# Two-element folds for small VectorE additions, reciprocals in a PSUM bank, and a three-bank rotation for query projections

### What does this kernel compute?

```python
# x: 2 x 512 x 128, all float32
y    = shared_mlp(x) + sum_of_top2_experts(x)              # gated MLPs, 128 -> 512 -> 128
q, k, v = y @ Wq, y @ Wk, y @ Wv                           # 16 heads of 64
def feats(data, is_query):
    dash = (data * 64**-0.25) @ proj.T                     # 64 features per head
    diag = sum(data**2) * 64**-0.5 / 2
    mx   = max(dash, axis=-1) if is_query else max(dash)   # per row and head, or one number
    return (exp(dash - diag - mx) + 1e-6) / 8
qf, kf = feats(q, True), feats(k, False)
den  = einsum('bnhm,bhm->bnh', qf, sum(kf, axis=1))
attn = einsum('bnhm,bhmd->bnhd', qf, einsum('bnhm,bnhd->bhmd', kf, v)) / den
o1   = layernorm(y + attn @ Wo)
x    = x + layernorm(o1 + elu(o1 @ W1 + b1) @ W2 + b2)
# then, with a gated linear map c2 of x, eight experts with GELU:
x    = x + sum_e coef[e] * (gelu(c2(x) @ w1[e]) @ w2[e])   # eight experts, two used per token
```

### Which lines change?

The two small additions of VectorE (maximum plus sum of squares, denominator plus a constant term) become reductions over pairs: both summands are written side by side into one tile, whose last axis has two elements. The term that is added to each denominator is worked out through a PSUM bank and written to all four tiles of a batch. The reciprocals of the first five tiles are written to that PSUM bank (bank 3, `scratch`) and read from there. Since that bank is taken, query projections rotate over banks 0 to 2. All four lists of steps have a new order; the longest runs of it are cut here.

```diff
@@ lists of steps, cut
-        fold_m 0, c_in 17-18, fold_m 1, c_in 19-21, y_tok 0, ... c_out 21-23, k_proj 2-5, fold_m 3, k_proj 6-7, q_proj 0, k_max 0,
-        q_proj 1, k_max 1, q_proj 2, y_tok 1, q_proj 3-4, ks 0, g 0, q_tr 0, kvo 0, q_tr 1, attn 0-1, q_tr 2, q_proj 5,
-        q_tr 3, attn 2-3, ks 1, g 1, ln_norm 0, w1 0-3, q_proj 6, w2 0-3, q_proj 7, ln_norm 1, q_tr 4, c2 0, f_in 0,
+        ... k_proj 0, y_tok 0, k_proj 1, fold_m 2-3, k_proj 2-7, q_proj 0,
+        k_max 0, y_tok 1, k_max 1, q_proj 1-3, ks 0, g 0, kvo 0, q_tr 0, q_proj 4, q_tr 1, attn 0-1, q_tr 2, q_proj 5,
+        q_tr 3, attn 2, ks 1, attn 3, g 1, ln_norm 0, w1 0-3, w2 0-3, q_proj 6-7, ln_norm 1, q_tr 4, c2 0, f_in 0-1,
     "scalar": """
-        exp_table 0, router 0, w_split 0-1, c_in 0-3, w_split 2, c_in 4-6, w_split 3, ...
-        k_proj 2-5, fold_m 3, k_proj 6-7, q_proj 0-1, k_exp 0-1, q_proj 2, k_exp 2-3, q_proj 3, q_exp 0-1, g 0, q_exp 2,
+        router 0, w_split 0-1, c_in 0-4, w_split 2, c_in 5, w_split 3, ...
+        k_proj 0, w_split 12-13, y 1, k_proj 1, exp_table 0,
+        fold_m 2-3, k_proj 2-7, q_proj 0, k_exp 0-2, q_proj 1, k_exp 3, q_proj 2-3, k_exp 4, q_exp 0, k_exp 5-7, g 0,
     "vector": """
-        router 0, x_split 0, route 0, w_split 0, c_in 0-3, x_split 1, ...
-        k_proj 0-4, fold_m 2, k_proj 5, fold_m 3, k_proj 6-7, k_max 0-1, q_proj 0, k_max 2, q_proj 1, y_tok 1, c2_acc 7,
-        q_proj 2-3, ks 0, q_den 0-2, attn_sum 0, q_den 3, attn_sum 1, q_proj 4, attn_sum 2-3, ks 1, ln_stat 0, q_den 4,
-        ln_norm 0, ln_out 0, q_proj 5, w1 0-3, elu 0-3, q_proj 6, enc_sum 0, ln_stat 1, ln_norm 1, w_split 14, ln_out 1,
+        router 0, x_split 0, w_split 0, route 0, c_in 0, x_split 1, ...
+        y_tok 0, k_proj 1, fold_m 2-3, k_proj 2-7, k_max 0-2, c2_acc 7, q_proj 0, y_tok 1, q_proj 1-3, ks 0, q_den 0-3,
+        attn_sum 0-1, q_proj 4-5, ks 1, attn_sum 2-3, ln_stat 0, q_den 4, ln_norm 0, ln_out 0, w1 0-1, elu 0, w1 2,
+        elu 1, w1 3, elu 2-3, enc_sum 0, ln_stat 1, q_proj 6, ln_norm 1, w_split 14, ln_out 1, w_split 15, c2 0,
@@ tiles
-        qmx = sb("qmx", [P, NT, H])
-        qdiag = sb("qdiag", [P, NT, H])
+        qpair = sb("qpair", [P, NT, H, 2])
-        cks = sb("cks", [P, H])
-        den = sb("den", [P, NT, H])
+        dpair = sb("dpair", [P, NT, H, 2])
@@ helpers
+        QRING = 3
+        scratch = bank[3]
+        EARLY_DEN = TPB + 1
+        def proj_bank(h, dd):
+            return bank[(2 * (h - NH) + dd) % QRING] if h >= NH else bank[2 * (h % 2) + dd]
+        def ring_before(job):
+            if job < QRING:
+                return ((s_sq, NH - 1), (s_kdd, NH - 1), (s_sq, NH))[job]
+            h, dd = divmod(job - QRING, 2)
+            return (s_qc, h + 1) if dd else (s_sq, NH + h + 1)
+        def den_out(i):
+            return scratch[:, (i + 1) * H:(i + 2) * H] if i < EARLY_DEN else rden[:, i, :]
@@ GpSimd q_exp
-                        pool.wait_ge(s_den, 2 * (i - 1))
+                        pool.wait_ge(s_den, 2 * (i - 1) - 1)
@@ ScalarE q_proj
-                        fn(sq[:, h % 3, :], bank[2 * u][:, :], ACT.Square, ...).then_inc(s_sq, 1)
+                        fn(sq[:, h % 3, :], proj_bank(h, 0)[:, :], ACT.Square, ...).then_inc(s_sq, 1)
-                            fn(qf[...], bank[2 * u + 1][:, :], ACT.Copy).then_inc(s_qc, 1)
+                            fn(qf[...], proj_bank(h, 1)[:, :], ACT.Copy).then_inc(s_qc, 1)
@@ TensorE q_proj: each job waits for the bank used three jobs before
+                        if q:
+                            pe.wait_ge(*ring_before(2 * (h - NH)))
+                        mm3(proj_bank(h, 0)[:, :], ...).then_inc(s_pj, 1)
+                        if q:
+                            pe.wait_ge(*ring_before(2 * (h - NH) + 1))
+                        mm3(proj_bank(h, 1)[:, :], ...).then_inc(s_dd, 1)
@@ VectorE q_proj
-                        v.tensor_tensor(qmd[:, i, hsl], qmx[:, i, hsl], qdiag[:, i, hsl], ALU.add).then_inc(s_qmd, 1)
+                        v.tensor_reduce(qmd[:, i, hsl], qpair[:, i, hsl, :], AX_X, ALU.add).then_inc(s_qmd, 1)
@@ VectorE ks
-                    v.tensor_reduce(cks[:, :], heads(ksB[:, :]), AX_X, ALU.add).then_inc(s_cks, 1)
+                    v.tensor_reduce(scratch[:, 0:H], heads(ksB[:, :]), AX_X, ALU.add).then_inc(s_cks, 1)
-                    v.tensor_scalar(cks[:, :], cks[:, :], EPS_KERN, None, ALU.mult).then_inc(s_cks, 1)
+                    v.tensor_scalar(dpair[:, i * TPB:(i + 1) * TPB, :, 1], scratch[:, 0:H].rearrange(...).broadcast_to([P, TPB, H]),
+                                    EPS_KERN, None, ALU.mult).then_inc(s_cks, 1)
@@ VectorE q_den
-                    v.tensor_tensor(den[:, i, :], den[:, i, :], cks[:, :], ALU.add).then_inc(s_den, 1)
+                    v.tensor_reduce(rden[:, i, :], dpair[:, i, :, :], AX_X, ALU.add).then_inc(s_den, 1)
-                    v.reciprocal(rden[:, i, :], den[:, i, :]).then_inc(s_rden, 1)
+                    v.reciprocal(den_out(i), rden[:, i, :]).then_inc(s_rden, 1)
-                    v.scalar_tensor_tensor(out=q, in0=q, scalar=EPS_KERN, in1=per_head(rden[:, i, :], H), ...)
+                    v.scalar_tensor_tensor(out=q, in0=q, scalar=EPS_KERN, in1=per_head(den_out(i), H), ...)
```

More of the change, by code:

```diff
@@ L77 @@
     "tensor": """
-        c_in 0-3, c_out 0-3, c_in 4-5, c_out 4, c_in 6-9, c_out 5-6, fold_vo 0-1, c_in 10, fold_vo 2-3, c_out 7-10,
-        c_in 11-15, c_out 11-13, c_in 16, c_out 14-16, fold_m 0, c_in 17-18, fold_m 1, c_in 19-21, y_tok 0, c_out 17-18,
-        c_in 22-23, c_out 19-20, fold_m 2, k_proj 0-1, c_out 21-23, k_proj 2-5, fold_m 3, k_proj 6-7, q_proj 0, k_max 0,
-        q_proj 1, k_max 1, q_proj 2, y_tok 1, q_proj 3-4, ks 0, g 0, q_tr 0, kvo 0, q_tr 1, attn 0-1, q_tr 2, q_proj 5,
@@ L87 @@
-        f_in 29-30, f_out 26-27, f_in 31, f_out 28, ln_norm 3, f_out 29-31""",
-    "scalar": """
-        exp_table 0, router 0, w_split 0-1, c_in 0-3, w_split 2, c_in 4-6, w_split 3, c_in 7-8, fold_vo 0-1, c_in 9-10,
-        w_split 4-6, fold_vo 2, c_in 11-12, fold_vo 3, c_in 13, w_split 7, c_in 14-17, w_split 8, c_in 18, fold_m 0,
-        w_split 9-10, c_in 19, y 0, fold_m 1, c_in 20-22, w_split 11, c_in 23, w_split 12-13, k_proj 0-1, fold_m 2, y 1,
-        k_proj 2-5, fold_m 3, k_proj 6-7, q_proj 0-1, k_exp 0-1, q_proj 2, k_exp 2-3, q_proj 3, q_exp 0-1, g 0, q_exp 2,
[L93 to L97, removed]
@@ L98 @@
-    "vector": """
-        router 0, x_split 0, route 0, w_split 0, c_in 0-3, x_split 1, c_in 4-8, c2_acc 0-1, c_in 9, x_bias 0, c_in 10,
-        c2_acc 2, c_in 11-16, c2_acc 3-4, c_in 17-19, fold_m 0, c2_acc 5-6, fold_m 1, y_tok 0, c_in 20-23, moe_coef 0,
-        k_proj 0-4, fold_m 2, k_proj 5, fold_m 3, k_proj 6-7, k_max 0-1, q_proj 0, k_max 2, q_proj 1, y_tok 1, c2_acc 7,
-        q_proj 2-3, ks 0, q_den 0-2, attn_sum 0, q_den 3, attn_sum 1, q_proj 4, attn_sum 2-3, ks 1, ln_stat 0, q_den 4,
-        ln_norm 0, ln_out 0, q_proj 5, w1 0-3, elu 0-3, q_proj 6, enc_sum 0, ln_stat 1, ln_norm 1, w_split 14, ln_out 1,
-        w_split 15, c2 0, q_proj 7, q_den 5, w_split 16, q_den 6-7, f_base 0, f_sum 0, attn_sum 4, f_sum 1, attn_sum 5,
-        w_split 17-18, attn_sum 6-7, ln_stat 2, ln_norm 2, f_sum 2-3, w_split 19, ln_out 2, w_split 20, f_sum 4, w1 4-7,
-        w_split 21, elu 4-7, f_sum 5, enc_sum 1, ln_stat 3, ln_norm 3, ln_out 3, f_sum 6-7""",
+        c_in 0-1, c_out 0, c_in 2-6, c_out 1-6, c_in 7-11, fold_vo 0, c_out 7-10, fold_vo 1, c_out 11, fold_vo 2-3,
@@ new lines @@
+        c_in 12-14, c_out 12, fold_m 0-1, c_in 15-16, c_out 13-14, c_in 17-19, c_out 15, c_in 20, c_out 16-18,
+        c_in 21-22, c_out 19, c_in 23, c_out 20-23, k_proj 0, y_tok 0, k_proj 1, fold_m 2-3, k_proj 2-7, q_proj 0,
+        k_max 0, y_tok 1, k_max 1, q_proj 1-3, ks 0, g 0, kvo 0, q_tr 0, q_proj 4, q_tr 1, attn 0-1, q_tr 2, q_proj 5,
+        q_tr 3, attn 2, ks 1, attn 3, g 1, ln_norm 0, w1 0-3, w2 0-3, q_proj 6-7, ln_norm 1, q_tr 4, c2 0, f_in 0-1,
+        kvo 1, f_in 2-3, f_out 0, f_in 4-5, f_out 1-3, f_in 6, f_out 4, f_in 7, attn 4, f_out 5, q_tr 5, f_out 6,
@@ new lines @@
+        q_tr 6, f_in 8, attn 5, q_tr 7, f_in 9-10, attn 6-7, f_in 11, f_out 7-8, f_in 12, f_out 9, f_in 13-14,
+        ln_norm 2, f_out 10-12, w1 4-5, f_in 15, f_out 13, f_in 16, w1 6-7, f_in 17, f_out 14, f_in 18, f_out 15-16,
+        f_in 19, f_out 17, f_in 20-21, f_out 18, f_in 22, f_out 19-21, w2 4-6, f_in 23, w2 7, f_out 22, f_in 24-25,
+        f_out 23, f_in 26, f_out 24-25, f_in 27-28, ln_norm 3, f_in 29, f_out 26, f_in 30-31, f_out 27-31""",
+    "scalar": """
+        router 0, w_split 0-1, c_in 0-4, w_split 2, c_in 5, w_split 3, c_in 6-9, fold_vo 0, c_in 10, w_split 4, c_in 11,
+        w_split 5, fold_vo 1-2, c_in 12, fold_vo 3, c_in 13-14, w_split 6-7, c_in 15, fold_m 0, c_in 16, w_split 8-9,
+        fold_m 1, c_in 17-21, w_split 10-11, c_in 22, y 0, c_in 23, k_proj 0, w_split 12-13, y 1, k_proj 1, exp_table 0,
```

(64 more changed lines are left out.)

### Where does the old version spend its time?

One profiled execution on the slowest core, in us unless ns is written; L12 is line 12 of the kernel. 1 busy time (PEld: TensorE's weight loads), 2 busy tenths in 40 slices (PEclk: granted clock), 3 DMA queues, 4 the chain that ended last, 5 costly groups with the idle time before them and its releaser, 6 DMA issues.

```text
span 247.4 us, 3133 instructions
## 1 busy us (share of the span) xinstructions
PE 227.0 (92%) x1011; PEld 157.6 (64%) x1011; DVE 164.2 (66%) x310; ACT 126.4 (51%) x206; POOL 99.0 (40%) x74
## 2 busy tenths in 40 slices
PE   3899999999999999789689898967999999999993
PEld 0467676668686888564379644943777667555851
DVE  2563362326595997999999998977947244826735
ACT  3523163228434446990398244758197235257630
POOL 2220541205428756898877767135512002400010
PEclk9999999999999999999999999995699999999999
DMA  5499945210010000000350016500001020100002
GB/s 154 146 200 219 340 160 170 85 42 5 0 45 0 0 3 0 0 0 0 127 216 5 0 32 203 180 0 3 0 0 42 3 85 0 42 3 1 0 0 85
DMA packets 16672, 16.06 MB, mean 65 GB/s; under 512 B 1272, under 2 KB 13048, under 8 KB 16528
## 3 DMA queue, kind: packets, MB, share of 16 engines
q1 hardware_dynamic: 16656, 15.86, 22.1%
HBM read 15.32 MB, written 0.54 MB: 64 GB/s over the span
## 4 chain that ended last, share of the span: by engine, by line
PE 78%; DVE 16%; issue 2%; DMA 1%; POOL 1%; SPq 0%; POOLq 0%
PE bank L686 13%; PE bank L687 12%; PE bank L688 12%; PE bank L869 11%; PE bank L723 8%; PE bank L823 6%; PE bank L692 4%; PE bank L788 3%; DVE qdiag L981 2%; DVE qmx L979 2%; DVE qmd L983 2%; PE bank L733 2%; PE bank L844 1%; PE bank L804 1%; PE bank L743 1%
## 5 line engine op out<-in xcount | busy, mean ns | idle before, releaser
L686 PE MATMUL bank<-xy,wring 128*128 128x512 f32 x78 | 39.8, 510 | 2.6 <-issue 1.7
L581 ACT ACTIVATE qf<-bank 128x512 f32<-128x512 f32 x40 | 24.0, 603 | 30.2 <-PE bank L688 29.6
L526 POOL TENSOR_TENSOR wring<-fbuf,wring 128x512 fp32r<-128x512 f32 x13 | 16.7, 1299 | 46.1 <-ACT wring L581 46.1
L581 ACT ACTIVATE hs<-bank 128x512 f32<-128x512 f32 x32 | 18.9, 598 | 30.9 <-PE bank L688 23.8
L687 PE MATMUL bank<-xy,wring 128*128 128x512 f32 x78 | 31.7, 406 | 0.0
L688 PE MATMUL bank<-xy,wring 128*128 128x512 f32 x78 | 31.5, 404 | 0.0
L869 PE MATMUL bank<-hs,dring 128*128 128x512 f32 x64 | 30.2, 592 | 0.0
L686 PE MATMUL bank<-wring,xy 128*128 128x512 f32 x64 | 26.5, 414 | 2.6 <-ACT qf L581 2.6
L581 ACT ACTIVATE sq<-bank 128x512 f32<-128x512 f32 x32 | 19.2, 601 | 15.0 <-PE bank L688 14.7
L559 POOL TENSOR_TENSOR prod<-qf,ksB 128x1024 f32<-128x1024 f32 x8 | 19.8, 2486 | 15.3 <-ACT qf L581 15.0
L920 DVE SCALAR_TENSOR_TENSOR hs<-bank,rt_w,qf 128x512 f32<-128x512 f32 x16 | 11.9, 749 | 20.8 <-PE bank L688 15.5
(11 more groups left out here) (129 smaller groups left out, 434.3 us busy)
## 6 DMA issues: line engine op xcount, KB each, us to landing
dring<-in_moe_w SPq DMA_DIRECT2D x8, 256.0 KB, 2.6
kf<-ce_scratch SPq DMA_DIRECT2D x1, 2048.0 KB, 8.9
kf<-in_moe_w SPq DMA_DIRECT2D x8, 256.0 KB, 4.7
fbuf<-in_skill_gate SPq DMA_DIRECT2D x4, 256.0 KB, 7.4
fbuf<-in_skill_up SPq DMA_DIRECT2D x4, 256.0 KB, 7.1
dring<-in_skill_down SPq DMA_DIRECT2D x4, 256.0 KB, 5.5
xT<-in_xT SPq DMA_DIRECT2D x2, 256.0 KB, 3.4
kf<-in_wvT SPq DMA_DIRECT2D x1, 512.0 KB, 5.6
```

Of the source, the lines that this page charges most:

```text
L526: g.tensor_tensor(block(key, 1), arrival(i)[0], block(key, 0).bitcast(F32), ALU.subtract).then_inc(s_w, 1)
L581: return nc.scalar.activation(out, in_, f, **k)
L686: mm(out, lhs(1), rhs(0), start=start, stop=False)
```

### How long did it take before?

| what | value |
|---|---|
| median of three runs | 247.2 us |
| the profiled execution, its own time | 249.15 us |
| its span in the profile | 247.4 us |
| TensorE matmul busy | 227.0 us (92%) |
| VectorE busy | 164.2 us (66%) |
| ScalarE busy | 126.4 us (51%) |
| GpSimd busy | 99.0 us (40%) |
| TensorE busy, 105 to 121 us | 14.60 of 16 us |
| TensorE busy, 121 to 142 us | 17.64 of 21 us |
| GpSimd busy, 105 to 121 us | 14.73 of 16 us |
| granted TensorE clock, 0 to 166 us | 1.00 |
| granted TensorE clock, 166 to 172 us | 0.57 |
| granted TensorE clock, 172 to 200 us | 0.91 |
| share of the chain that ended last | PE 78%, DVE 16% |

### What did the forecast say?

The prediction took TensorE, 92% busy, to set the end, so only its idle time could come back. Its terms: 247.2 - 3.5 - 1.5 - 1 + 0.5 = 241.7 us, range 236.5 to 246.5 us.

### Did it help?

Faster: a run takes 2.8% less time than it did.

The changed kernel takes 241.32 us (median of four runs, 241.15 to 241.44), the kernel before 248.44 us in the same comparison; the ratio is 0.9715, 95% interval 0.964 to 0.979. The profiled execution of the changed kernel took 241.15 us, its span is 239.4 us at a mean granted clock of 0.999; before, the span was 247.4 us at 0.979. The spans differ by 8.0 us.

What follows compares the result with a forecast made beforehand.

Steps and rivals of the forecast that it cites:

- That the long additions wait for GpSimd, and reductions do not: VectorE's chain, about 104 to 127 us: small additions wait for GpSimd; as reductions they fall to about 0.17 to 0.25 us.
- 11.3 us less on VectorE: Three groups of small VectorE additions: 16 x 0.28 + 8 x 0.6 + 2 x 1.0 = 11.3 us removed.
- That PSUM reciprocals keep the scaling from inheriting the wait: Normalisation on line 1007, already at its plain 1.2 us: reciprocals read from PSUM should keep the wait off it.
- TensorE's waits of 1.52 and 1.05 us in the query projections: TensorE idle time in the query projections, counted among the waits behind VectorE's chain that could come back.
- 3.5 us back before 127 us: TensorE idle time before 127 us, in query projections and for normalised tiles: 3.5 us expected back.
- 1.5 us back between the second key products and the second layer norm: TensorE idle time after 127 us, including 2.25 us for the layer norm at 165.60 us: 1.5 us expected back.
- 1 us back from the clock: Granted clock fell to 0.57 just after idle time near 165 us; a shorter gap may give 1 us back.
- 0.5 us lost to three banks: Query projections: three banks instead of four tie TensorE closer to ScalarE, which also holds key exponentials; 0.5 us lost.
- the two terms for waits: TensorE idle time expected back: 3.5 us before 127 us and 1.5 us after it.
- The way to the other side: Three-bank rotation and new order leave TensorE waiting for ScalarE copies at lower clock: 2 us loss, 249 us; slower 0.06.

Runs made afterwards that it cites:

- the folds alone: The kernel before, old order, four banks, nothing in PSUM, with the two small additions as reductions over pairs: 244.94 us, ratio 0.989.
- Four other kernels with the new order: Kernel before with new order: 254.22 us; with pair reductions too: 247.56 us. Changed kernel with additions put back: 250.70 us; with reciprocals in SBUF: 244.17 us.
- the gap filled to 0.56 us: The kernel before with two extra 128x512 float32 matmuls in TensorE's idle gap ahead of the second layer norm's transposes: 246.92 us, ratio 0.9955.

### Why was the prediction right, and which of its terms were off?

I had forecast 241.7 us, range 236.5 to 246.5, and 57% for faster by over 2%. Measured: 241.32 us against 248.44 us, ratio 0.9715.

The main cause is that VectorE's small instructions and scalings in the softmax and denominator chain no longer wait for GpSimd to finish an instruction. It takes both halves of the change. With the two additions put back alone the kernel took 250.70 us, 9.4 us more; in the trace 4.9 us of this are idle time of TensorE, 3.4 us lost clock, and the remaining 1.2 us lie ahead of the first query addition. With the reciprocals put back into SBUF alone it took 244.17 us, 2.9 us more at the same full clock. The additions went from 446 and 834 ns to 170 and 186 ns, and the scaling behind them stayed at 1221 ns for the five early tiles. VectorE still waits for GpSimd's products, as data: 7.0 us in all, 4.8 us before.

Of the 8.0 us between the two profiled spans, the clock behind the second layer norm's transposes is the largest part, 3.7 us. The stretch from TensorE's small transpose for the maximum over the key features (96.59 us before; called the key maximum below) to these transposes, in which the chain lies, gave 2.5 us, and the part ahead of it 1.8 us.

- **That the long additions wait for GpSimd, and reductions do not: right.** In the trace before, two of the small instructions end within 0.1 us of the end of a GpSimd multiplication (118.89 against about 118.83 us, 121.20 against 121.16 us), while a reduction between them kept its 1.22 us. The exclusive port lock of the Trainium skill ("SBUF — State Buffer", "SBUF: two separate sides") fits all of these rows.
- **11.3 us less on VectorE: right.** It was 11.8 us in the three groups.
- **That PSUM reciprocals keep the scaling from inheriting the wait: right, and worth more than I said.** I had given it no term of its own. With the folds alone, in the old order, the scaling rose from 1225 to 1718 ns, and the stretch from the key maximum to the second layer norm's transposes was only 0.8 us shorter than before. With the reciprocals back in SBUF it was 2.5 us longer than in the changed kernel.
- **That TensorE's waits of 1.52 and 1.05 us in the query projections belong to the VectorE chain: wrong.** With the folds alone they stayed at 1.51 and 1.05 us. Both end at a ScalarE copy, which came behind two key exponentials (2.19 us from 101.58 us, 2.20 us from 105.58 us), and the additions ahead of the one that starts at 107.75 us were all short (0.17 us). In the changed kernel these projections still wait 2.1 us in all.
- **3.5 us back before 127 us: too much.** TensorE's idle time up to there fell from 5.5 to 3.1 us, 0.4 us of it in the query projections and 2.0 us around the denominators. With the wait of 0.88 us at 142 us, which also went, the work up to the key products of the second batch came out 3.5 us shorter, counted from the key maximum (96.59 to 142.14 us before, 94.79 to 136.82 us after).
- **A term that was missing: 1.8 us at the start.** The new order splits the first weight ahead of the routing arithmetic, and the first matmul on split operands starts at 7.87 us instead of 9.42 us. The diff showed it and I left it out of the sum. The key maximum comes at 94.79 us instead of 96.59 us. Four other kernels with the new order had it at 95.45 to 95.95 us, so the order does not explain 0.7 to 1.2 us of the 1.8; what does stays open.
- **1.5 us back between the second key products and the second layer norm: wrong.** The wait for the layer norm did fall, from 2.25 to 1.39 us. But the stretch grew from 142.14 to 165.60 (23.5 us) to 136.82 to 161.34 (24.5 us). The new order puts the last query projections behind the second feed-forward matmuls, so that TensorE waits 1.20 us for ELU values where it had projections to do.
- **1 us back from the clock: mis-sized.** It was 3.7 us in the profiled executions, less in the median ones, as the kernel before was profiled at a mean clock of 0.979 and had 0.986 in its median run. The profile before had granted 0.57 from 166 to 172 us and 0.91 from 172 to 200 us, which is 6 x 0.43 + 28 x 0.09 = 5.1 us of lost clock; I counted a fifth of it. The same work behind the second layer norm's transposes took 81.8 us before and 78.1 us after. It took 77.9 us with the folds alone in the old order, at a clock of 1.00, so the new order has no share in it.
- **0.5 us lost to three banks: right.** In the new order the query projections wait 1.69 us in all with four banks and 2.15 us with three.

In spans the sum is 1.8 + 3.5 - 1.1 + 3.7, which is the 8.0 us but for rounding. The forecast's 5.5 us met the time partly by luck: the two terms for waits were too high, the clock and the start too low, and the forecast went from a median of 247.2 us where the kernel before came out at 248.4 us in the comparison.

The way to the other side that I had named, a new order that leaves TensorE waiting at a lower clock, is real: the new order alone, without the folds and the PSUM bank, took 254.22 us. But the longest wait there, 4.67 us, came from VectorE's scaling (3.03 and 3.30 us), not from ScalarE and three banks.

Two things stay open. No run had the folds and the PSUM operands in the old order, so the share of the new order in the gain is not known; with the folds but without the PSUM operands it gave 247.56 us, no gain. And it is open what exactly makes the clock fall. In the kernel before it fell to 0.50 from about 167 to 177 us after a gap of 2.25 us; with the folds alone the same gap was there, at 165.70 us, and the clock stayed at 1.00. With the gap filled to 0.56 us it still fell in nine of ten runs, to a mean of 0.990 to 0.993. With the additions put back it fell at 101 us after a gap of 1.78 us, and the changed kernel has the same gap without a fall. The Trainium skill, "TensorE: Matmul & The Clock Gate", Part 1, makes the clock follow how busy TensorE has been; the trace agrees that the falls come after idle stretches, and no run here shows which ones suffice.

### What carries over to other kernels?

A small VectorE instruction that takes far more than its like elsewhere in the same trace is waiting for something; lay its end beside the ends of GpSimd's instructions. Take the wait off every instruction of the chain, as the reductions over pairs and the PSUM operands did here, because fixing only the first hands the wait to the next one (5.2 us taken off, 3.9 us back). An order of steps is fitted to the durations it was made for: the same new order was a loss of 6.1 us with the long additions, gave nothing with short ones whose scaling still waited (247.56 against 248.09 us), and was part of a gain of 6.8 us once the scaling did not wait either. Whether it was needed for that gain no run shows.

### What did the runs show of the hardware that I had not expected?

- A scaling over 128x1024 with two SBUF inputs took 3.03 to 3.30 us beside a continuously busy GpSimd and 1.22 us with its small second operand in PSUM, although that operand is 16 numbers per row.
- The wait goes both ways. Three GpSimd multiplications took 8.05 us beside scalings with both inputs in SBUF and 7.07 us when the scalings read their second input from PSUM.
- A small scalar multiplication that writes 64 numbers per row took 1062 ns with its source in SBUF and 235 ns with its source in PSUM, in the same order of steps (means of two).
- The same kernel on the same chip ran at mean clocks from 0.973 to 0.993, and its time followed: 250.88 us at 0.973 and 246.81 us at 0.993. The changed kernel had 0.999 or 1.000 in every run.
